# Paged attention on one core: new values written in place by SyncE, gathers ahead on GpSimd, a store amid the page loads, the block table in SBUF

## The chip, the cores and the metric

The kernel runs on one NeuronCore of one Trainium2 chip. The metric is the device time of one execution in microseconds (us). A sequencer feeds each engine: TensorE (PE, with its weight loads PEld), VectorE (DVE), ScalarE (ACT), GpSimd (POOL) and SyncE (SP), which only issues DMAs. All DMAs share 16 DMA engines.

## The reference

```python
# x: (64, 32, 512); HQ = 32 query heads, HK = 8 key heads, D = 128
q, k, v = x @ Wq.T, x @ Wk.T, x @ Wv.T            # per head; q and k: RMS norm, then rotary position
kc = k_cache[block_table].reshape(bsz, 512, HK, D)  # 16 pages of 32 keys for each sequence
vc = v_cache[block_table].reshape(bsz, 512, HK, D)
k_all = jnp.concatenate([kc, k], axis=1)            # 544 keys
v_all = jnp.concatenate([vc, v], axis=1)
scores = jnp.where(valid, einsum(q, k_all) * SCALE, -1e30)
o = einsum(softmax(scores), v_all)
x = x + o @ Wo.T
x = x + base1(x) + lora1(x)                         # then lora2, then base3 + lora3
```

## The kernel before

There are three stages. `project` computes queries, keys and values and writes them to scratch tensors in HBM. `attend` computes the attention of 64 sequences. `finish` applies the output projection and the three adapter layers. The change is in `attend` alone.

In `attend` a unit is one key head with its four query heads, 128 rows (4 heads of 32 tokens), and there are 8 units in a sequence. Each engine walks the 512 units in a software pipeline written by hand (`over_units`, whose loop body is 16 units, thus two sequences). For a unit, ScalarE (L721, `split_high`) and VectorE (L783, `split_low`) split keys and queries into a high and a low part; TensorE multiplies them three ways (L840 to L842, `score`) one step later; VectorE masks and finds the maximum (L793); ScalarE exponentiates (L730); TensorE transposes the probabilities (L856, `turn_probs`) and ScalarE copies them out of PSUM (L737); TensorE multiplies them by four tiles of 128 cached values (L881, `weigh`, three steps after the scores). Four units are a group, half a sequence's output. The 32 new values of a group's four heads are multiplied by a tile of their own (L893, `weigh_new`, in two pairs of heads), and the last of it signals `group_done`. ScalarE then copies the group to `oT` (L751, `group_out`), after the previous store of that half has landed, and SP stores it.

The buffers hold two sequences each (`par`): `kqraw` for raw keys and queries, `v` with four gathered tiles and, as a fifth, the block-diagonal tile of new values, in which row group h holds head h of both halves and the rest is zero. `oT` has one buffer for each half.

SP's order for sequence b (`sequence`) is: queries, keys and 16 pages of b+1 (`load_keys`, L606 to L613, after all splits of b-1); in every second sequence the page numbers of two sequences, from HBM to 32 registers (`fetch_pages`, L601); the new values of b+2 to a staging tile `v_new` (L621, after POOL has used the last ones); for the first eight sequences also an eighth of the key cache to SBUF (L644); and the two halves of the output of b-1 (`store`, L628). From the ninth sequence on, pages come from the cache in SBUF.

POOL's order for sequence b (`gather`) is: wait until the gathers of b-1 have landed; row numbers (L684) and sequence length (L688); mask (L690); wait for group b-2 and for `v_new`; four copies of new values to `v` (L699); four indirect DMAs, one for each tile of 128 value rows of 4 KB (L703). All four count on one semaphore, `v_loaded[par]`, for which TensorE waits whole before its first `weigh` of a sequence.

Of the kernel before, what the change touches and what calls it, by code (L numbers as in the profile page):

```python
# [24 lines left out]
P = 128  # L25
# [463 lines left out]
def attend(nc, ps, a, scratch):  # L489


    with ExitStack() as ctx:
# [26 lines left out]
        kqhi = sb("kqhi", [P, RING, KEYS + P], F32R)  # L519
        kqlo = sb("kqlo", [P, RING, KEYS + P], F32R)  # L520
        v = sb("v", [P, 2, KEY_TILES, HK * D])
        v_new = sb("v_new", [P, 2, HALVES, D])
        key_pos = sb("key_pos", [P, KEYS])
        mask = sb("mask", [P, 2, KEYS])
        seqlen_i = sb("seqlen_i", [P, BATCH], I32)
# [12 lines left out]
        probsT = sb("probsT", [P, 2, GATHERS, P])  # L538
        probsT_new = sb("probsT_new", [P, 2, P])
        oT = sb("oT", [P, HALVES, HALF_HEADS * REP * SEQ])  # L540
        ident = sb("ident", [P, P])
        warm = sb("warm", [P, 1])

        consts_loaded = sem("consts_loaded")
        kcache_loaded = sem("kcache_loaded")
        kq_loaded = [sem("kq_loaded0"), sem("kq_loaded1")]
        v_loaded = [sem("v_loaded0"), sem("v_loaded1")]
        v_new_loaded = [sem("v_new_loaded0"), sem("v_new_loaded1")]
        v_new_placed = sem("v_new_placed")
        o_stored = [sem("o_stored0"), sem("o_stored1")]  # L550
        pool_passed = sem("pool_passed")
        dve_passed = sem("dve_passed")
# [42 lines left out]
        @block.sync  # L595
        def _(sp):
            page = [sp.alloc_register(f"page{j}") for j in range(2 * NPP)]

            def fetch_pages(b):

                sp.load(page, a["block_table"][0:1, bass.ds(NPP * (b + 1), 2 * NPP)])  # L601

            def load_keys(b, par, side, source):

                wait(sp, kq_lo_ready, HK * (b - 1))
                sp.dma_start(kqraw[:, par, NPP + 1:BLOCKS, :, :].rearrange("d g h s -> d (g h s)"),  # L606
                             scratch["q"][bass.ds(b, 1), :, :, :].rearrange("o d h s -> d (o h s)"))\
                  .then_inc(kq_loaded[par], 16)
                sp.dma_start(kqraw[:, par, NPP, :, :], scratch["k"][bass.ds(b, 1), :, :, :]
                             .rearrange("o d h s -> d (o h) s")).then_inc(kq_loaded[par], 16)  # L610
                for j in range(NPP):
                    at = sp.snap(page[NPP * side + j], min_val=0, max_val=PAGES - 1)
                    sp.dma_start(kqraw[:, par, j, :, :], source[:, bass.ds(at, 1), :, :])\  # L613
                      .then_inc(kq_loaded[par], 16)

            def load_new_v(b, par):

                wait(sp, v_new_placed, HALF_HEADS * (b - 1))
                for half in range(HALVES):
                    src = scratch["v"][bass.ds(SEQ * b, SEQ), HALF * half:HALF * half + HALF]  # L620
                    sp.dma_start(v_new[:, par, half, :], src.rearrange("s (h d) -> h s d", h=HALF_HEADS))\  # L621
                      .then_inc(v_new_loaded[par], 16)

            def store(b):
                for half in range(HALVES):
                    heads = slice(HALF_HEADS * REP * half, HALF_HEADS * REP * (half + 1))
                    sp.wait_ge(oT_ready, HALVES * b + half + 1)
                    sp.dma_start(scratch["o"][bass.ds(b, 1), :, heads, :].rearrange("o d h s -> d (o h s)"),  # L628
                                 oT[:, half, :]).then_inc(o_stored[half], 16)

            def is_number(b, *numbers):
                return isinstance(b, int) and b in numbers

            def sequence(b, par, source, cache_part=None):

                if not is_number(b, 0, BATCH - 1):
                    load_keys(b + 1, 1 - par, par, source)
                if par == 1 and not is_number(b, BATCH - 1):
                    fetch_pages(b + 2)
                if not is_number(b, 0, BATCH - 2, BATCH - 1):  # L640
                    load_new_v(b + 2, par)
                if cache_part is not None:
                    pages = slice(PAGES // CACHE_PARTS * cache_part, PAGES // CACHE_PARTS * (cache_part + 1))
                    sp.dma_start(kcache[:, pages, :, :], a["k_cacheT"][:, pages, :, :]).then_inc(kcache_loaded, 16)  # L644
                if not is_number(b, 0):
                    store(b - 1)


            for b in range(2):
                fetch_pages(2 * b - 1)  # L650
                load_new_v(b, b)
                load_keys(b, b, 1 - b, a["k_cacheT"])
            load_new_v(2, 0)
            for b in range(CACHE_PARTS):
                sequence(b, b % 2, a["k_cacheT"], b)
            sp.wait_ge(kcache_loaded, 16 * CACHE_PARTS)
            with sp.Fori(CACHE_PARTS // 2, BATCH // 2 - 1) as i:
                for par in range(2):
                    sequence(sp.snap(2 * i + par), par, kcache)
            sequence(BATCH - 2, 0, kcache)  # L660
            sequence(BATCH - 1, 1, kcache)
            store(BATCH - 1)
            for half in range(HALVES):
                sp.wait_ge(o_stored[half], 16 * BATCH)

        @block.gpsimd
        def _(pool):
# [9 lines left out]
            def gather(i, par):  # L677

                b = 2 * i + par
                if not isinstance(b, int):  # L680
                    b = pool.snap(b)

                wait(pool, v_loaded[1 - par], 16 * GATHERS * (i + par))
                pool.tensor_copy(vrow_now[:, par, :], vrow[:, bass.ds(GATHERS * b, GATHERS)])\  # L684
                    .then_inc(now_ready, 1)


                pool.tensor_copy(seqlen_now[:, par:par + 1], seqlen[:, bass.ds(b, 1)]).then_inc(now_ready, 1)  # L688
                wait_all(pool, pool_passed, (now_ready, 2 * (b + 1)), (scores_masked, HK * (b - 1)))
                pool.tensor_scalar(mask[:, par, :], key_pos[:, :], seqlen_now[:, par:par + 1], MASKED,  # L690
                                   ALU.is_ge, ALU.mult).then_inc(mask_ready, 1)


                wait_all(pool, pool_passed, (mask_ready, b + 1), (group_done, HALVES * (b - 1)),
                         (v_new_loaded[par], 16 * HALVES * (i + 1)))

                for h in range(HALF_HEADS):
                    rows = slice(SEQ * h, SEQ * h + SEQ)
                    pool.tensor_copy(v[rows, par, GATHERS, :].rearrange("s (f c) -> s f c", f=HALVES)  # L699
                                     [:, :, D * h:D * h + D], v_new[rows, par, :, :]).then_inc(v_new_placed, 1)  # L700
                wait_all(pool, pool_passed, (v_new_placed, HALF_HEADS * (b + 1)))
                for j in range(GATHERS):
                    pool.indirect_dma_start(  # L703
                        v[:, par, j, :], None, a["v_rows"],
                        bass.IndirectOffsetOnAxis(ap=vrow_now[:, par, j:j + 1], axis=0))\
                        .then_inc(v_loaded[par], 16)

            gather(0, 0)
            gather(0, 1)
# [118 lines left out]
        def _(pe):  # L828
# [37 lines left out]
            def weigh(i, n):  # L866

                u, par, b_par, half = PAIR * i + n, n % 2, (n // HK) % 2, (n % HK) // HALF_HEADS
                group, place = (PAIR // HALF_HEADS) * i + n // HALF_HEADS, n % HALF_HEADS
                if n % HK == 0:
                    pe.wait_ge(v_loaded[b_par], 16 * GATHERS * (i + n // PAIR + 1))
                    pe.wait_ge(v_new_placed, HALF_HEADS * (2 * i + n // HK + 1))
                if place == 0:
                    wait(pe, oT_ready, group - 1)
                pe.wait_ge(probsT_ready, u + 1)
                for j in range(GATHERS):  # L880
                    last = pe.matmul(ps[:, OUT_BANK + half, P * place:P * place + P],  # L881
                                     v[:, b_par, j, D * (n % HK):D * (n % HK) + D], probsT[:, par, j, :],
                                     start=(place == 0 and j == 0), stop=False)
                last.then_inc(pv_done, 1)

            def weigh_new(i, n, heads):

                group, half = (PAIR // HALF_HEADS) * i + n // HALF_HEADS, (n // HALF_HEADS) % HALVES
                b_par = (n // HK) % 2
                pe.wait_ge(probsT_new_ready, group + 1)  # L890
                for h in heads:
                    cols = slice(HALF * half + D * h, HALF * half + D * h + D)
                    last = pe.matmul(ps[:, OUT_BANK + half, P * h:P * h + P], v[:, b_par, GATHERS, cols],  # L893
                                     probsT_new[:, half, :], start=False, stop=(h == HALF_HEADS - 1))
# [479 lines left out]
```

## Time and profile before

| | us |
|---|---|
| three runs: median (lowest to highest) | 2457.37 (2454.8 to 2462.36) |
| the profiled execution | 2451.69 |
| its span, first to last instruction | 2449.9 |
| TensorE busy | 2316.7 (95%) |
| VectorE, ScalarE, GpSimd busy | 1737.5, 1650.8, 1003.4 |
| mean share of the granted TensorE clock | 0.983 |

The profile is of one execution. PE's busy time counts a pipelined matmul to its modelled end. Idle time of an engine is put down to what released it; "issue" means that the profile shows nothing that was waited for by that very instruction. In the timelines, each row is an instruction or a run of like ones, and the bracket at its end is the idle time of the engine before it, with the releaser.

### The profile page before, as it was taken

How to read it: one execution, taken by the hardware profiler on the slowest of the kernel's cores; microseconds unless marked ns; L12 is line 12 of the kernel's file. 1: busy time of each engine (PE TensorE's matmuls, PEld its weight loads, DVE VectorE, ACT ScalarE, POOL GpSimd, SP SyncE). 2: the span in 40 equal slices, each digit the busy share in tenths (PEclk: the TensorE clock that was granted, in tenths of full speed). 3: DMA queues.
4: the chain of work that ended last, by engine and by line, in shares of the span. 5: the costliest groups of instructions: out<-in, count | busy, mean ns of one | idle time of the engine just before them, and what ended most of it. 6: DMA issues, size and time to landing. Idle time of an engine off the chain costs nothing. (4 is left out here: it accounts for less than half of the span.)

```text
span 2449.9 us, 54024 instructions
## 1 busy us (share of the span) xinstructions
PE 2316.7 (95%) x15264; PEld 2078.5 (85%) x15264; DVE 1737.5 (71%) x3873; ACT 1650.8 (67%) x4618; POOL 1003.4 (41%) x1080
## 2 busy tenths in 40 slices
PE   8999999975999999999999999999996999999998
PEld 7888888855889999999999999999995777777776
DVE  4299999985888999888898889998895322222222
ACT  4488888864787888888888888888885322222221
POOL 0033322324444444444444544444443344444443
PEclk9999999987999999999999999999998999999999
DMA  5234343447998878878788788888876333333331
GB/s 187 91 116 134 113 131 114 117 120 243 312 308 277 291 277 275 292 269 292 274 299 270 271 276 271 298 282 285 272 251 221 116 98 100 95 98 93 102 97 61
DMA packets 418699, 495.29 MB, mean 202 GB/s; under 512 B 35986, under 2 KB 339138, under 8 KB 416068
## 3 DMA queue, kind: packets, MB, share of 16 engines
q1 hardware_dynamic: 372868, 347.19, 43.6%
q0 software_dynamic: 45760, 147.31, 17.5%
q8 instruction: 25, 0.41, 0.1%
q14 instruction: 46, 0.38, 0.0%
HBM read 290.94 MB, written 88.08 MB: 155 GB/s over the span
## 5 line engine op out<-in xcount | busy, mean ns | idle before, releaser
L881 PE MATMUL banks<-a_probsT,a_v 128*128 128x128 f32 x4096 | 546.1, 276 | 36.8 <-DMA a_v<-in_v_rows,a_vrow_now 32.0
L881 PEld LDWEIGHTS banks<-a_probsT,a_v 128*128 128x128 f32 x4096 | 499.2, 192 | 45.5 <-issue 43.5
L783 DVE TENSOR_TENSOR a_kqlo<-a_kqraw,a_kqhi 128x672 fp32r<-128x672 f32 x512 | 438.1, 856 | 36.7 <-ACT a_kqhi L721 36.4
L793 DVE CUSTOM_DVE_ANT_0 a_scores<-banks,a_mask 128x544 f32<-128x544 f32 x512 | 368.1, 719 | 128.3 <-PE banks L842 106.7
L737 ACT COPY a_probsT<-banks 128x512 f32<-128x512 f32 x512 | 301.7, 589 | 152.6 <-PE banks L856 150.9
L721 ACT CAST a_kqhi<-a_kqraw 128x672 fp32r<-128x672 f32 x512 | 381.7, 746 | 24.5 <-DMA a_kqraw<-in_k_cacheT 24.5
L730 ACT ACTIVATE a_probs<-a_scores,a_nmax 128x544 f32<-128x544 f32 x512 | 387.5, 757 | 6.6 <-DVE a_nmax L793 3.9
L840 PE MATMUL banks<-a_kqhi 128*128 128x272 f32 x1024 | 340.5, 333 | 45.5 <-DVE a_kqlo L783 45.4
L703 POOL DMA_INDIRECT a_v<-in_v_rows,a_vrow_now x256 | 273.7, 1069 | 114.8 <-issue 62.3
L856 PE MATMUL banks<-a_ident,a_probs 128*128 128x128 f32 x2048 | 308.8, 273 | 12.4 <-ACT a_probsT L737 12.0
L1091 POOL DMA_INDIRECT f_down<-in_down,f_down_now x192 | 217.4, 1132 | 244.8 <-PE banks L1272 194.9
L481 PE MATMUL banks<-p_wh,p_xh 128*128 128x512 f32 x768 | 300.0, 391 | 7.9 <-DVE p_wl L338 7.9
L481 PE MATMUL banks<-p_wh,p_xl 128*128 128x512 f32 x768 | 299.7, 390 | 0.0
L481 PE MATMUL banks<-p_wl,p_xh 128*128 128x512 f32 x768 | 299.7, 390 | 0.0
L246 POOL TENSOR_TENSOR p_rinv<-p_mean_sq,p_minus_half 128x8 f32<-128x8 f32 x80 | 134.7, 1683 | 400.0 <-DVE p_mean_sq L390 400.0
L842 PE MATMUL banks<-a_kqhi,a_kqlo 128*128 128x272 f32 x1024 | 298.0, 291 | 0.0
L841 PE MATMUL banks<-a_kqlo,a_kqhi 128*128 128x272 f32 x1024 | 297.2, 290 | 0.0
L807 DVE TENSOR_SCALAR a_probs<-a_probs,a_rsum 128x512 f32<-128x512 f32 x512 | 258.9, 506 | 0.0
L856 PEld LDWEIGHTS banks<-a_ident,a_probs 128*128 128x128 f32 x2048 | 243.9, 141 | 15.9 <-issue 15.2
L1230 PE MATMUL banks<-f_woh,f_oh 128*128 128x512 f32 x512 | 227.4, 444 | 22.0 <-DVE f_wol L1198 19.9
L840 PEld LDWEIGHTS banks<-a_kqhi 128*128 128x128 f32 x1024 | 196.6, 192 | 46.4 <-issue 45.4
L288 ACT ACTIVATE p_square<-banks 128x128 f32<-128x128 f32 x640 | 174.5, 320 | 77.0 <-PE banks L481 75.9
(120 smaller groups left out, 4385.5 us busy)
## 6 DMA issues: line engine op xcount, KB each, us to landing
a_kqraw<-a_kcache SPq DMA_DIRECT2D x880, 128.0 KB
q_scratch<-p_xstage SPq DMA_DIRECT2D x128, 256.0 KB, 2.8
a_kqraw<-q_scratch SPq DMA_DIRECT2D x64, 512.0 KB
o_scratch<-a_oT SPq DMA_DIRECT2D x128, 256.0 KB
f_o_raw<-o_scratch SPq DMA_DIRECT2D x128, 256.0 KB
a_kqraw<-in_k_cacheT SPq DMA_DIRECT2D x144, 128.0 KB
p_wraw<-in_w_all SPq DMA_DIRECT2D x12, 1024.0 KB, 5.4
v_scratch<-p_vout SPq DMA_DIRECT2D x32, 256.0 KB, 2.0
```

Source lines behind the costliest of these rows:

```text
L481: last = pe.matmul(ps[:, n % BANKS, :], x_part[:, t // X_TILES, kt, cols], w_part[:, c, kt, :], start=(kt == 0 and x_part is xh and w_part ...
L703: pool.indirect_dma_start(v[:, par, j, :], None, a["v_rows"], bass.IndirectOffsetOnAxis(ap=vrow_now[:, par, j:j + 1], axis=0))\
L721: act.copy(kqhi[:, n % RING, :].rearrange("d (j s) -> d j s", s=PSIZE), kqraw[:, par, :, n % HK, :])\
L730: act.activation(probs[:, n % SLOTS, :], scores[:, par, :], ACT.Exp, bias=nmax[:, par:par + 1], scale=-1.0, accum_out=sums[:, n % 4:n % 4 ...
L737: act.copy(probsT[:, par, :, :].rearrange("k j q -> k (j q)"), ps[:, turn_bank(n), :])\
L783: dve.tensor_tensor(kqlo[:, n % RING, :].rearrange("d (j s) -> d j s", s=PSIZE), kqraw[:, par, :, n % HK, :], kqhi[:, n % RING, :].bitcast ...
L793: dve.tensor_tensor_reduce(scores[:, par, :].rearrange("q (a k) -> q a k", a=2), ps[:, 2 * par:2 * par + 2, 0:HALF_KEYS], mask[:, (n // HK ...
L840: pe.matmul(out, kqhi[:, slot, q_cols], kqhi[:, slot, keys], start=True, stop=False)
L841: pe.matmul(out, kqhi[:, slot, q_cols], kqlo[:, slot, keys], start=False, stop=False)
L842: last = pe.matmul(out, kqlo[:, slot, q_cols], kqhi[:, slot, keys], start=False, stop=True)
L856: last = pe.transpose(ps[:, turn_bank(n), P * j:P * j + P], probs[:, n % SLOTS, P * j:P * j + P], ident[:, :])
L881: last = pe.matmul(ps[:, OUT_BANK + half, P * place:P * place + P], v[:, b_par, j, D * (n % HK):D * (n % HK) + D], probsT[:, par, j, :], s ...
```

## The change

SP now writes the new values straight into the tile `v`, with four DMAs of 32 rows instead of two of 128 into a staging tile, for b+1 instead of b+2, after group b-1 is done. POOL's four copies go, and its wait for the gathers of b-1 becomes one for those of b-2. Each gathered tile has a semaphore of its own, for which TensorE waits just before the first matmul on that tile, and TensorE waits for the new values at the first `weigh_new`. SP stores half 0 of b-1 after the twelfth of the sixteen pages, half 1 where both stood. The block table is loaded to SBUF once, and the page numbers are read from there; SP waits for that transfer and for the zeroing of `v` at the start.

```diff
-        v_new = sb("v_new", [P, 2, HALVES, D])
+        block_table = sb("block_table", [1, NPP * (BATCH + 2)], I32)
...
-        v_loaded = [sem("v_loaded0"), sem("v_loaded1")]
+        v_loaded = [[sem(f"v_loaded{par}_{j}") for j in range(GATHERS)] for par in range(2)]
...
-                sp.load(page, a["block_table"][0:1, bass.ds(NPP * (b + 1), 2 * NPP)])
+                sp.load(page, block_table[0:1, bass.ds(NPP * (b + 1), 2 * NPP)])
...
                 for j in range(NPP):
+                    if j == 3 * NPP // 4 and not is_number(b, 0, 1):
+                        store(b - 2, 0)
...
             def load_new_v(b, par):
 
-                wait(sp, v_new_placed, HALF_HEADS * (b - 1))
-                for half in range(HALVES):
-                    src = scratch["v"][bass.ds(SEQ * b, SEQ), HALF * half:HALF * half + HALF]
-                    sp.dma_start(v_new[:, par, half, :], src.rearrange("s (h d) -> h s d", h=HALF_HEADS))\
-                      .then_inc(v_new_loaded[par], 16)
+                wait(sp, group_done, HALVES * (b - 1))
+                src = scratch["v"][bass.ds(SEQ * b, SEQ), :].rearrange("s (f h d) -> h s f d", f=HALVES, h=HALF_HEADS)
+                for h in range(HALF_HEADS):
+                    rows = slice(SEQ * h, SEQ * h + SEQ)
+                    sp.dma_start(v[rows, par, GATHERS, :].rearrange("s (f c) -> s f c", f=HALVES)
+                                 [:, :, D * h:D * h + D], src[h]).then_inc(v_new_loaded[par], 16)
...
-                if not is_number(b, 0, BATCH - 2, BATCH - 1):
-                    load_new_v(b + 2, par)
+                if not is_number(b, 0, BATCH - 1):
+                    load_new_v(b + 1, 1 - par)
...
                 if not is_number(b, 0):
-                    store(b - 1)
-
-
+                    store(b - 1, 1)
+
+
+            sp.dma_start(block_table[:, :], a["block_table"]).then_inc(block_table_loaded, 16)
+            sp.wait_ge(block_table_loaded, 16)
+            sp.wait_ge(zeroed, 1)
...
-                wait(pool, v_loaded[1 - par], 16 * GATHERS * (i + par))
+                for j in range(GATHERS):
+                    wait(pool, v_loaded[par][j], 16 * i)
...
-                wait_all(pool, pool_passed, (mask_ready, b + 1), (group_done, HALVES * (b - 1)),
-                         (v_new_loaded[par], 16 * HALVES * (i + 1)))
-
-                for h in range(HALF_HEADS):
-                    rows = slice(SEQ * h, SEQ * h + SEQ)
-                    pool.tensor_copy(v[rows, par, GATHERS, :].rearrange("s (f c) -> s f c", f=HALVES)
-                                     [:, :, D * h:D * h + D], v_new[rows, par, :, :]).then_inc(v_new_placed, 1)
-                wait_all(pool, pool_passed, (v_new_placed, HALF_HEADS * (b + 1)))
+                wait_all(pool, pool_passed, (mask_ready, b + 1), (group_done, HALVES * (b - 1)))
...
-                if n % HK == 0:
-                    pe.wait_ge(v_loaded[b_par], 16 * GATHERS * (i + n // PAIR + 1))
-                    pe.wait_ge(v_new_placed, HALF_HEADS * (2 * i + n // HK + 1))
...
                 for j in range(GATHERS):
+                    if n % HK == 0:
+                        pe.wait_ge(v_loaded[b_par][j], 16 * (i + 1))
...
+                if half == 0 and 0 in heads:
+                    pe.wait_ge(v_new_loaded[b_par], 16 * HALF_HEADS * (i + 1))
```

SP, the end of the odd sequence in its loop, before (the last page, then the rest; rows are line, operation, tiles and shape, and the semaphores waited for):

```order
L613 DMA a_kqraw<-a_kcache 128x256
L601 TENSOR_LOAD in_block_table_ptr
L601 ISA
L601 REGISTER_ALU
L601 TENSOR_LOAD in_block_table
L66 REGISTER_ALU
L621 ISA [waits a_v_new_placed]
L621 DMA a_v_new<-v_scratch 128x1x128
...
L628 ISA [waits a_oT_ready]
L628 DMA o_scratch<-a_oT 128x512
```

Both stores stand behind the register loads and the new values. The same place in the changed kernel, from the twelfth page on:

```order
L631 ISA [waits a_oT_ready]
L631 DMA o_scratch<-a_oT 128x512
...
L615 DMA a_kqraw<-a_kcache 128x256
L601 ISA
L601 TENSOR_LOAD a_block_table
L66 REGISTER_ALU
L624 ISA [waits a_group_done]
L624 DMA a_v<-v_scratch 32x2x128
...
L631 ISA [waits a_oT_ready]
L631 DMA o_scratch<-a_oT 128x512
```

One store has moved ahead of the last four pages (L615 stands four times there), the pointer load is gone, and four DMAs of new values (L624) wait for the group.

POOL, the odd sequence in its loop, before:

```order
L684 ISA [waits a_v_loaded0]
L684 COPY a_vrow_now<-a_vrow 128x4
...
L690 TENSOR_SCALAR a_mask<-a_key_pos,a_seqlen_now 128x544 [waits a_scores_masked]
L66 REGISTER_ALU [waits a_mask_ready]
L699 COPY a_v<-a_v_new 32x2x128 [waits a_group_done,a_v_new_loaded1]
L699 COPY a_v<-a_v_new 32x2x128 x3
L66 REGISTER_ALU
L703 DMA a_v<-in_v_rows,a_vrow_now 128x1024 [waits a_v_new_placed]
L703 DMA a_v<-in_v_rows,a_vrow_now 128x1024 x3
```

The same turn in the changed kernel:

```order
L693 ISA [waits a_v_loaded1_2,a_v_loaded1_3,a_v_loaded1_1,a_v_loaded1_0]
L693 COPY a_vrow_now<-a_vrow 128x4
...
L699 TENSOR_SCALAR a_mask<-a_key_pos,a_seqlen_now 128x544 [waits a_scores_masked]
L66 REGISTER_ALU [waits a_mask_ready]
L705 DMA a_v<-in_v_rows,a_vrow_now 128x1024 [waits a_group_done]
L705 DMA a_v<-in_v_rows,a_vrow_now 128x1024 x3
```

The first wait names the buffer's own semaphores (1), no longer those of the sequence before (0), and nothing stands between the wait for the group and the gathers.

## Rows read from the trace of the kernel before

**Rows 1.** The page, DMA busy tenths in 40 equal slices of the span.

```profile
DMA  5234343447998878878788788888876333333331
```

**Rows 2.** Timeline of VectorE: start us, us, engine, line, operation; first split of sequence 35.

```profile
1272.67 0.85 DVE L783 TENSOR_TENSOR a_kqlo<-a_kqraw,a_kqhi 128x672 fp32r<-128x672 f32 x1
```

**Rows 3.** Busy time in stretches: stretch, us, engines' busy us, granted clock, DMA share, GB/s.

```profile
577.00:766.56 189.56, 171.81 (x1396) 168.47 (x1396) 153.07 (x424) 148.66 (x315) 82.36 (x97) 0.96 0.87 295
766.56:1822.88 1056.32, 1023.49 (x8752) 1014.00 (x8750) 935.64 (x2593) 917.64 (x1945) 495.96 (x593) 1.00 0.83 281
1568.32:1606.08 37.76, 37.57 (x325) 37.17 (x324) 34.62 (x97) 33.78 (x73) 17.71 (x22) 1.00 0.86 289
1450.06:1461.00 10.94, 10.81 (x93) 10.44 (x91) 9.51 (x28) 9.46 (x21) 2.69 (x3) 1.00 0.98 347
708.80:718.00 9.20, 8.64 (x59) 8.46 (x60) 6.04 (x18) 6.40 (x14) 3.54 (x4) 0.81 0.86 274
```

**Rows 4.** Waits of PEld, us, times, longest: 766.56 to 1822.88, then 577 to 766.56.

```profile
PEld banks L881 <- issue: 34.3, 34, 2.8
PEld banks L856 <- issue: 7.9, 13, 1.0
...
PEld banks L881 <- issue: 9.2, 7, 2.0
PEld banks L856 <- issue: 7.3, 3, 3.0
```

**Rows 5.** Timeline of POOL, sequences 34 to 36.

```profile
1264.06 0.66 POOL L684 COPY a_vrow_now<-a_vrow 128x4 int32 x1 [8.62 <-DMA a_v<-in_v_rows,a_vrow_now]
...
1267.50 2.44 POOL L699 COPY a_v<-a_v_new 32x256 f32<-32x256 f32 x4 [0.28 <-POOL a_mask L690]
1270.76 1.38 POOL L703 DMA_INDIRECT a_v<-in_v_rows,a_vrow_now  x1 [0.82 <-POOL a_v L699]
...
1274.97 0.94 POOL L703 DMA_INDIRECT a_v<-in_v_rows,a_vrow_now  x1 [0.30 <-issue]
1283.02 0.19 POOL L684 COPY a_vrow_now<-a_vrow 128x4 int32 x1 [7.11 <-DMA a_v<-in_v_rows,a_vrow_now]
...
1304.55 0.19 POOL L684 COPY a_vrow_now<-a_vrow 128x4 int32 x1 [9.83 <-DMA a_v<-in_v_rows,a_vrow_now]
```

**Rows 6.** Timeline of TensorE, around the first value product of two sequences.

```profile
1283.28 1.06 PE L881 MATMUL banks<-a_probsT,a_v 128*128 128x128 f32 x8
1284.18 0.61 PE L893 MATMUL banks<-a_probsT_new,a_v 128*128 128x128 f32 x4
...
1304.72 1.13 PE L881 MATMUL banks<-a_probsT,a_v 128*128 128x128 f32 x8 [2.56 <-DMA a_v<-in_v_rows,a_vrow_now]
```

**Rows 7.** Timeline of ScalarE, half 0 of the output in sequences 34 and 35.

```profile
1259.69 0.59 ACT L751 COPY a_oT<-banks 128x512 f32<-128x512 f32 x1 [1.30 <-DMA o_scratch<-a_oT]
...
1278.01 0.57 ACT L751 COPY a_oT<-banks 128x512 f32<-128x512 f32 x1
```

**Rows 8.** Instructions of L601 and L621: duration in ns, min/median/max, first and last start.

```profile
L601 SPq TENSOR_LOAD <-in_block_table_ptr x33: 877/1300/3393, 552.0 to 1795.9; - x33
L601 SPq TENSOR_LOAD <-in_block_table x33: 3397/3522/3983, 552.9 to 1797.4; - x33
...
L621 SPq DMA_DIRECT2D a_v_new<-v_scratch x128: 534/610/1061, 556.9 to 1801.9; - x128
```

**Rows 9.** Timeline of SP's issues in sequence 35.

```profile
1271.41 0.35 SPq L606 DMA_DIRECT2D a_kqraw<-q_scratch  x1
...
1272.46 11.39 SPq L613 DMA_DIRECT2D a_kqraw<-a_kcache  x16
1289.11 1.47 SPq L621 DMA_DIRECT2D a_v_new<-v_scratch  x2
1290.88 0.96 SPq L628 DMA_DIRECT2D o_scratch<-a_oT  x2
```

**Rows 10.** DMA issues: engine, count, KB each, median us to landing.

```profile
a_page_of_row<-in_page_of_row POOLq DMA_DIRECT2D x1, 128.0 KB, 2.3
```

More of the change, by code:

```diff
@@ L545, in attend @@
         kcache_loaded = sem("kcache_loaded")
+        block_table_loaded = sem("block_table_loaded")
         kq_loaded = [sem("kq_loaded0"), sem("kq_loaded1")]
-        v_loaded = [sem("v_loaded0"), sem("v_loaded1")]
+        v_loaded = [[sem(f"v_loaded{par}_{j}") for j in range(GATHERS)] for par in range(2)]
         v_new_loaded = [sem("v_new_loaded0"), sem("v_new_loaded1")]
-        v_new_placed = sem("v_new_placed")
         o_stored = [sem("o_stored0"), sem("o_stored1")]
@@ L616, in load_new_v, with store @@
             def load_new_v(b, par):
-                wait(sp, v_new_placed, HALF_HEADS * (b - 1))
-                for half in range(HALVES):
-                    src = scratch["v"][bass.ds(SEQ * b, SEQ), HALF * half:HALF * half + HALF]
-                    sp.dma_start(v_new[:, par, half, :], src.rearrange("s (h d) -> h s d", h=HALF_HEADS))\
-                      .then_inc(v_new_loaded[par], 16)
[L624 to L629, printed above, removed]
+                wait(sp, group_done, HALVES * (b - 1))
[4 more added lines that the diff above has]
+                                 [:, :, D * h:D * h + D], src[h]).then_inc(v_new_loaded[par], 16)
+            def store(b, half):
+                heads = slice(HALF_HEADS * REP * half, HALF_HEADS * REP * (half + 1))
+                sp.wait_ge(oT_ready, HALVES * b + half + 1)
+                sp.dma_start(scratch["o"][bass.ds(b, 1), :, heads, :].rearrange("o d h s -> d (o h s)"),
+                             oT[:, half, :]).then_inc(o_stored[half], 16)
             def is_number(b, *numbers):
@@ L637, in sequence @@
                     load_keys(b + 1, 1 - par, par, source)
+                if is_number(b, BATCH - 1):
+                    store(b - 1, 0)
                 if par == 1 and not is_number(b, BATCH - 1):
                     fetch_pages(b + 2)
-                if not is_number(b, 0, BATCH - 2, BATCH - 1):
-                    load_new_v(b + 2, par)
+                if not is_number(b, 0, BATCH - 1):
+                    load_new_v(b + 1, 1 - par)
                 if cache_part is not None:
@@ L652, in _ @@
                 load_keys(b, b, 1 - b, a["k_cacheT"])
-            load_new_v(2, 0)
             for b in range(CACHE_PARTS):
@@ L661, in _ @@
             sequence(BATCH - 1, 1, kcache)
-            store(BATCH - 1)
+            for half in range(HALVES):
+                store(BATCH - 1, half)
             for half in range(HALVES):
@@ L705, in gather @@
                         bass.IndirectOffsetOnAxis(ap=vrow_now[:, par, j:j + 1], axis=0))\
-                        .then_inc(v_loaded[par], 16)
+                        .then_inc(v_loaded[par][j], 16)
             gather(0, 0)
```

## The prediction

> **What bounds the kernel now.** I read four things in this order: the page's slices, the busy times of chosen stretches, the waits of TensorE's weight loads, and the timelines of POOL, TensorE and SP inside two sequences. Attention fills slices 10 to 31 of the page. The 16 DMA engines are seven to nine tenths busy in nearly all of them, and in no other stage [rows 1], so every transfer that moves may collide with another. I mark a sequence by the first of its eight residual subtractions on VectorE (L783), and call that time W. One such row, 1272.67, opens sequence 35 [rows 2], which the timelines below show.
>
> Of the stretches [rows 3], the first holds nine sequences (189.56 us, 21.1 each: the stage that also copies the key cache to SBUF), the second 54 (1056.32 us, 19.56 each), and the third two neighbours without a stall, 37.76 us, 18.88 each, in which TensorE is busy 37.57 us. So 18.88 is what TensorE's own work asks for, and anything over it is a stall. The reader is to see that VectorE (34.62) and ScalarE (33.78) have 3 to 4 us to spare per pair, so neither stops TensorE at 18.88.
>
> The stalls stand in the waits of the weight loads [rows 4]. They are labelled "issue", since the matmul of the same line waits for the semaphore. In the 54 sequences, 34.3 us lie before L881 (probabilities times values, by value tile) and 7.9 us before L856 (the transposes); in the first nine, 9.2 and 7.3.
>
> **Where L881's stall is from.** On POOL [rows 5] one turn of the loop is 1264.06 to 1283.02, 18.96 us, and it closes on itself: POOL may only begin sequence b when the four gathers of b-1 have landed. It then spends 0.66 on row numbers, some 2 on the mask (from there to 1267.50), 2.44 on four copies of the new values, 0.82 on a wait for them, and about 5 us on four issues, the last ending at 1275.91; the landing is seen 7.11 us later, the next one 9.83 after its last issue. That turn is as long as TensorE's 18.88, so every slower landing goes straight into TensorE. [Rows 6] show both outcomes. At 1283.28 (W + 10.6) TensorE finds its values; a sequence later it gets them at 1304.72, 21.44 us on instead of 18.88, after 2.56 us idle.
>
> **Where L856's stall is from.** ScalarE copies half 0 of the output only when the last store of that half has landed: 1.30 us lost at 1259.69 [rows 7]. SP issued that store late. In the odd sequence it first loads the block table from HBM into registers, 1.30 for the pointer and 3.52 for 32 registers [rows 8], and only then issues new values and stores [rows 9]: its pages end at 1283.85, its stores start at 1290.88.
>
> **The change, part by part.**
>
> *Gathers first.* Four copies (2.44) and their wait (0.82) leave POOL, 3.3 us a sequence. More important, the wait for the gathers of b-1 becomes one for those of b-2, long landed. The gathers of b+1 then start when group b-1 is done. That is the second pair of L893, at 1284.18 plus 0.61, W + 12.1 [rows 6]. Four issues 1.4 us apart, with 0.94 for the last, end at about W + 17.4, which is 12.1 us ahead of their first use, at W + 18.88 + 10.6 = W + 29.5. Today's landings take 7.1 to 9.8 us after the last issue [rows 5], so 2.3 to 5 us are in hand, and the one semaphore per tile adds the 4.2 us between the first and the last issue for tile 0. They also fall after SP's pages, not across the start of them. I count L881's stall gone.
>
> *A store amid the pages.* Half 0 of b-1 is in SBUF at 1278.58, W + 5.9 [rows 7]. SP reaches page 12 at about W - 1.3 + 1.1 + 12 x 0.71 = W + 8.3 [rows 9]; it need not wait, with 2.4 us in hand. The four pages behind it go 0.6 us later. The store lands a good 10 us before its buffer is wanted. L856's stall goes.
>
> *Block table in SBUF.* The pointer load (1.30) goes for certain. What 32 registers cost from SBUF no row shows. The lower end is a register move per value, about 1 us, the upper end today's 3.52; I take 2.0, nearer the lower, since HBM's round trip is what leaves. The trace's 3.52 for 32 is 0.11 us a register. The Trainium skill ("Runtime: NRT & Kernel Launch", Instruction fetch mechanics) puts register loads at about 200 ns each even in bulk, which would be 6.4 us here; the trace has half, and the trace decides.
>
> *New values by SP.* Two issues become four per sequence. The pair takes 1.47, and singles 0.53 to 1.06 with a median of 0.61 [rows 8, 9]. With the register work, 0.8 each, thus 6.4 us in two sequences against 3.5. The same 128 KB move. They wait for group b-1 (W + 12.1), and SP comes there at about W + 12; behind that wait stand the second store and the next keys, which can't start before W + 17.3 anyway. TensorE needs the values 15 us later.
>
> *SP as a whole*, for two sequences: queries, keys and pages 2 x 12.44 = 24.9; four stores at 0.63 with their register work, 2.5; new values 6.4; registers 2.0; 0.7 allowed for the loop's branch. That is 36.5 us against 37.76. SP has 1.3 us to spare in a pair, so it is the next bound, and a near one.
>
> *The start.* The table's transfer and its wait (2.3 as the row-number table takes [rows 10], and 0.5 to issue) and two more issues (1.3) are added; the pointer (1.3) and about 1.3 of the register load leave. First keys come 1.5 us later. The wait for zeroed values costs nothing, since filling them is VectorE's first work of the stage, done while the table flies. On TensorE, three more semaphore waits a sequence stand before matmuls that follow anyway: nothing.
>
> **The sum.** The 54 sequences: 1056.3 - 54 x 18.88 = 36.8 us. That agrees with the 34.3 + 7.9 idle, of which a part is taken up later. The first nine: 9 x 18.88 would be 169.9, but DMA sets a floor. They move 295 GB/s x 189.56 us = 55.9 MB, 6.2 MB each; the fullest stretch gave 347 GB/s at a share of 0.98, which is 17.9 us, and an even 320 is 19.4. I take 19.4, so 189.6 - 174.6 = 15, less 1 for the unevenness, 14. Part of it is the clock. After the 3.0 us stall before L856 the granted clock of the next 9.20 us is 0.81 [rows 3, 4]: a stretch at the lower of the levels 1.2 and 2.4 GHz, which goes with the stall. Start: -1.5. Left-over stalls in odd sequences, where SP ends 1 us late: -2. Total 36.8 + 14 - 1.5 - 2 = 47.3, say 47. The profiled execution took 2451.69, so it becomes 2404.7. It lies 5.7 us under the median of the three runs, 2457.37, which becomes **2410**.
>
> **The rivals.**
>
> A. *SP takes part of it back.* If the load keeps 3.5 us, or the four issues take 0.9 each, the pair on SP is 38.0 to 38.4 and the keys come late in every even sequence. 27 pairs at up to 0.64 us lose 17: **2427**. For: the budget above. Against: issues of this tile had a median of 0.61.
>
> B. *The gathers still land late.* DMA is the scarce thing and the same bytes fly. Then only the stores' share comes, 7.9 + 7.3 = 15: **2442**. For: 0.83 busy in the mean. Against: the two clean sequences had 0.86, and 289 GB/s.
>
> C. *Nothing moves*, because stalls reappear elsewhere at the same length: **2457**.
>
> D. *Slower: SP becomes the bound above today's pace.* Place: the four issues of new values in SP's loop. It decides from a pair above 2 x 19.56 = 39.1 us, which is 1.13 us per issue; the longest today is 1.06. At 1.2 the pair is 39.7, 27 x 0.6 = 16 us more than now: **2473**. A rule of the Trainium skill speaks for it ("DMA: Bandwidth & Descriptors", Rules for kernel authors): join small transfers, as those under 64 KB pay mostly overhead, and these go from 64 to 32 KB. What the trace shows is that the overhead is the 0.6 us of SP, and the budget holds it.
>
> E. *More.* Nine first sequences reach 18.9 too and nothing is left over: 2451.69 - 57, median **2400**.
>
> **The numbers.** Forecast 0.62, A 0.14, B 0.08, C 0.04, D 0.06, E 0.06. The range reaches from E to B's near side, 2397 to 2437. The forecast's own is 2401 to 2421. About 0.3% (7 us) is what a measurement can tell: faster by more 0.90, within it 0.04, slower 0.06.
>
> **What would show it.** Right: POOL's wait for gathers at L684 (503.3 us) is replaced by one for L893; the last gather of a turn is issued near W + 17; idle before L881 and L856 falls from 59 us to under 8; pairs of sequences take 37.8; the granted clock shows no dip from 700 to 720 us. For A or D: ScalarE waits for keys at its L721 line, and SP shows no wait before its queries. For B: TensorE still waits for the gathered values, in tile 3. The prediction is wrong if the 1245.9 us from the first sequence's start to the last's (189.56 + 1056.32) shrink by less than 30 or if the projection or the last stage changes by over 3 us.

## The result, and the profile after

The changed kernel takes 2395.42 us (median of 4 runs, 2392.99 to 2396.41) against 2457.36: ratio 0.9744, 95% interval 0.9727 to 0.9761. It is 62 us faster. The forecast was 2410, range 2397 to 2437, so the gain was a third larger than forecast and the median lies 1.6 us under the range. The profiled execution took 2392.99, 58.7 us less than the profiled one of before.

The busy times in stretches of the changed kernel. The stretches are, as in [rows 3], the first nine sequences, the other 54, and a pair of neighbours (stretch, us, busy us of PE, PEld, DVE, ACT, POOL, granted clock, DMA share, GB/s); the last row is inside sequence 8:

```profile
580.92:753.83 172.91, 165.60 (x1405) 164.55 (x1405) 154.91 (x424) 147.85 (x314) 52.08 (x56) 0.97 0.93 320
753.83:1765.07 1011.24, 1010.64 (x8739) 1010.67 (x8739) 945.96 (x2592) 916.16 (x1946) 354.26 (x376) 1.00 0.86 292
1253.00:1290.40 37.40, 37.40 (x326) 37.40 (x325) 35.02 (x97) 33.90 (x73) 13.00 (x14) 1.00 0.86 295
...
735.00:753.00 18.00, 13.12 (x114) 12.88 (x112) 10.86 (x31) 9.37 (x22) 4.51 (x6) 0.95 0.91 309
```

The reader is to see that TensorE is busy for 1010.64 of 1011.24 us, so next to no stall is left in the 54 sequences. A pair takes 37.40 us, not 37.76 (the pair shown is measured from the sixth subtraction of sequence 35 to that of 37). The first nine took 16.7 us less than before although one of them, the last, has a hole.

The waits of the weight loads over the whole kernel, to be laid beside [rows 4] (us, times, longest):

```profile
PEld banks L842 <- issue: 50.9, 1, 50.9
...
PEld banks L882 <- issue: 6.5, 1, 6.5
```

The first is TensorE's wait for the first keys of the stage. What was 34.3 and 9.2 us before the value product is the second, one wait. It is no gather's: TensorE's own row puts it down to ScalarE's copy of the probabilities, and ScalarE, which splits keys before it copies, waits for keys there:

```profile
753.05 0.75 ACT L723 CAST a_kqhi<-a_kqraw 128x672 fp32r<-128x672 f32 x1 [7.85 <-DMA a_kqraw<-a_kcache]
```

The hole also costs clock. TensorE has stood idle for 6.3 us, and in the next 11.17 us, the first part of sequence 9, the granted clock is 0.82:

```profile
753.83:765.00 11.17, 10.57 (x77) 10.60 (x78) 9.66 (x25) 9.83 (x22) 2.17 (x1) 0.82 0.64 213
```

POOL's timeline, beside [rows 5] (start us, us, engine, line, operation, idle before it and its releaser). Sequence 35 starts at 1241.30 here:

```profile
1254.22 1.02 POOL L705 DMA_INDIRECT a_v<-in_v_rows,a_vrow_now  x1 [8.63 <-PE banks L896]
...
1258.04 0.93 POOL L705 DMA_INDIRECT a_v<-in_v_rows,a_vrow_now  x1 [0.30 <-issue]
```

The gathers of sequence 36 are released by the last matmul of sequence 34's second group, at W + 12.9, and the last of them is issued by W + 17.7. SP, beside [rows 8] and [rows 9]:

```profile
L601 SPq TENSOR_LOAD <-a_block_table x33: 1875/2093/2108, 552.8 to 1738.9; - x33
...
L624 SPq DMA_DIRECT2D a_v<-v_scratch x256: 563/593/704, 554.9 to 1760.5; - x128
```

```profile
1241.44 7.93 SPq L615 DMA_DIRECT2D a_kqraw<-a_kcache  x12
1249.65 0.36 SPq L631 DMA_DIRECT2D o_scratch<-a_oT  x1
1250.16 2.45 SPq L615 DMA_DIRECT2D a_kqraw<-a_kcache  x4
1255.14 2.97 SPq L624 DMA_DIRECT2D a_v<-v_scratch  x4
1258.37 0.37 SPq L631 DMA_DIRECT2D o_scratch<-a_oT  x1
1259.43 0.35 SPq L606 DMA_DIRECT2D a_kqraw<-q_scratch  x1
```

The table's load takes 2.09 us for 32 registers, the issues 0.59 each, and the next queries go out at 1259.43, 0.7 us before sequence 36 starts; in the kernel before they went out at 1292.54, 1.1 us after sequence 36 had started at 1291.47.

### The profile page after: what moved, and what is told of

It reads as the page before. It is cut to its first block and busy times, and to the rows that moved or that the text cites. A ratio compares the mean times of both kernels' runs of the same rounds, so it can differ in the third digit from the quotient of the medians.

```text
span 2391.2 us, 53986 instructions
## 1 busy us (share of the span) xinstructions
PE 2295.1 (96%) x15264; PEld 2069.8 (87%) x15264; DVE 1749.1 (73%) x3873; ACT 1646.7 (69%) x4618; POOL 832.6 (35%) x824
## 3 DMA queue, kind: packets, MB, share of 16 engines
q0 software_dynamic: 45760, 147.31, 18.7%
## 5 line engine op out<-in xcount | busy, mean ns | idle before, releaser
L705 POOL DMA_INDIRECT a_v<-in_v_rows,a_vrow_now x256 | 259.6, 1014 | 598.1 <-PE banks L896 536.0
L723 ACT CAST a_kqhi<-a_kqraw 128x672 fp32r<-128x672 f32 x512 | 381.3, 745 | 34.3 <-DMA a_kqraw<-in_k_cacheT 26.5
L809 DVE TENSOR_SCALAR a_probs<-a_probs,a_rsum 128x512 f32<-128x512 f32 x512 | 253.9, 496 | 0.0
```

Of the source, the lines that this page charges most:

```text
L723: act.copy(kqhi[:, n % RING, :].rearrange("d (j s) -> d j s", s=PSIZE), kqraw[:, par, :, n % HK, :])\
```

## The experiments

Ratios are to the kernel before on the same chip. The four chips of the experiments ran the kernel before at medians of 2447 to 2450 us; on one of them the changed kernel was taken again. Times of stretches and waits are from one profiled execution each.

> The changed kernel once more, as the base on this chip: ratio to the kernel before 0.973 to 0.978.

It was at 2394.21, ratio 0.9776 (0.9745 to 0.9807), and that is what the experiments are laid beside.

**The three parts, alone and in pairs.** The change has a table part (T), a store part (S) and a gather part (G: new values by SP, no copies on POOL, a semaphore per tile). Six runs, the kernel before and the changed kernel make all eight combinations.

T alone, on the kernel before:

```diff
-                sp.load(page, a["block_table"][0:1, bass.ds(NPP * (b + 1), 2 * NPP)])
+                sp.load(page, block_table[0:1, bass.ds(NPP * (b + 1), 2 * NPP)])
```

> The kernel before with the block table in SBUF, nothing else. Theory (three stalls of different causes): SP gets 1.3 + 3.5 - 2.1 = 2.7 us back in each odd sequence, so the store of half 0 is issued that much earlier and ScalarE's 20.6 us of waits for it fall to under 8; the idle time before the transposes (15.2 us) falls likewise, that before L881 (43.5) stays or grows. Time 5 to 12 us less: ratio 0.995 to 0.998. Rival (SP is not on the path at all): ratio 1.000. Rival (SP's load is what all of it hangs on): ratio below 0.985.

S alone:

```diff
                 for j in range(NPP):
+                    if j == 3 * NPP // 4 and not is_number(b, 0, 1):
+                        store(b - 2, 0)
```

> The kernel before with the store of half 0 after the twelfth page, nothing else. Theory: ScalarE's 20.6 us of waits for the store and the 15.2 us idle before the transposes go, but POOL's closed turn of 19 us keeps the sequences at its pace, so L881's 43.5 us stay or grow and only 5 to 15 us are won, ratio 0.994 to 0.998. Rival (independent terms that add): the full 15 us and more with the clock, ratio 0.992 or less.

G alone (the changed kernel with T and S taken back):

> The changed kernel without the store amid the pages and without the table in SBUF: the new values by SP, the gathers without copies, a semaphore per tile. Theory: L881's idle time goes (43.5 to under 5), L856's stays at 15 or grows, since SP has 2.9 us more in a pair and its stores come later still; SP's pair would be 24.9 + 2.5 + 6.4 + 5.3 + 0.7 = 39.8 us against TensorE's 37.4, so SP sets the pace: 19.9 us a sequence in the steady part, ratio 0.995 to 1.01. Rival (SP's issues overlap its other waits, the budget is too careful): ratio 0.980 to 0.985.

T and S together, without G:

> The kernel before with the block table in SBUF and the store of half 0 amid the pages, POOL's copies and closed turn kept. Theory (the even sequences lost their time because SP, late by the register load, sent its pages while the gathers had to land): the table alone cures that, the store adds nothing: ratio to the kernel before 0.984 to 0.989 as with the table alone, idle before L881 about 24 us. What then remains to the changed kernel, 15 us or so, is the gathers' part. Rival (the store was hidden by the register load and now shows): ratio 0.980.

The changed kernel without S, then without T:

```diff
-                    if j == 3 * NPP // 4 and not is_number(b, 0, 1):
-                        store(b - 2, 0)
...
+                    store(b - 1, 0)
                     store(b - 1, 1)
```

> The changed kernel with both stores behind the new values again. Theory: with the table in SBUF the store of half 0 is issued by W+17 in time for its buffer, 8 us before it is wanted: ratio as the changed kernel's, 0.974 to 0.978. Rival (SP's order matters, four issues of new values stand ahead of the store): ScalarE waits for the store again, more than 5 us in all, ratio 0.980 or more.

> The changed kernel with the block table read from HBM. Theory: SP's pair is 24.9 + 2.5 + 6.4 + 5.3 + 0.7 = 39.8 us against TensorE's 37.4, so SP sets the pace at 19.9 us a sequence, ScalarE waits for keys in the even ones by over 50 us in all, and the 54 sequences take 1074 us: ratio 1.00 to 1.01. Rival (the store amid the pages frees ScalarE, so part is won): ratio 0.99.

| parts | ratio | 95% interval | 54 sequences, us | idle before the value product, whole kernel, us |
|---|---|---|---|---|
| none | 1 | | 1056.3 | 43.5 |
| T | 0.9865 | 0.9838 to 0.9891 | 1031.1 | 24.1 |
| S | 0.9995 | 0.9976 to 1.0014 | 1055.8 | 51.6 |
| G | 1.0135 | 1.0108 to 1.0162 | 1077.5 | 45.0 |
| T, S | 0.9906 | 0.9883 to 0.9928 | 1051.1 | 38.4 |
| G, S | 1.0077 | 1.0049 to 1.0105 | 1074.9 | 53.2 |
| G, T | 0.9800 | 0.9773 to 0.9827 | 1009.9 | 2.2 |
| G, T, S | 0.9776 | 0.9745 to 0.9807 | 1010.9 | one wait, above |

The parts do not add. G alone is slower than before, and with the table it gives nearly the whole. The direction was foreseen from SP's budget: its pair without the table was put at 39.8 us, thus 19.9 a sequence, and 54 sequences took 1077.5, which is 19.95. ScalarE's waits in that kernel show which wait took the gathers' place:

```profile
ACT a_kqhi L716 <- DMA a_kqraw<-a_kcache: 64.9, 17, 7.5
```

That 19.95 meets 19.9 so closely is in part luck. In these 54 sequences SP itself waits 25.3 us for other engines, so its own pair takes about 39.0 us, and the rest of the time comes on top: the granted clock is 0.97, and TensorE is busy 1035.64 us where the changed kernel has 1010.64. Two things expected of G alone also failed. The ratio of 1.0135 lies above 0.995 to 1.01. And the idle time before the value product, expected under 5 us, stayed at 45.0; its cause is another, since TensorE's own rows put it down to ScalarE's copies, which come after the late keys:

```profile
PE banks L875 <- ACT a_probsT L732: 42.7, 11, 6.0
```

What was not foreseen is T: the smallest edit won 35 us by itself (2411.85 against 2446.83), where 5 to 12 were expected, and the idle time before the value product, which was to stay or grow, fell from 43.5 to 24.1. Its stretches, as in [rows 3]:

```profile
575.13:746.04 170.91, 165.85 (x1396) 163.72 (x1396) 153.85 (x425) 148.74 (x315) 79.68 (x94) 0.98 0.95 321
746.04:1777.10 1031.06, 1016.96 (x8751) 1011.06 (x8749) 938.23 (x2594) 916.02 (x1945) 504.17 (x595) 1.00 0.84 288
```

The 54 sequences win 25.3 of the 45.1 us that the whole change wins there. The first nine win 18.6, no less than the 16.7 of the whole change. In the waits of its weight loads, over the 54 sequences, the transposes have no row left and the value product keeps 19.3 us of 34.3:

```profile
PEld banks L885 <- issue: 19.3, 25, 1.5
```

S alone won nothing, where 5 to 15 us were expected, though it took all of ScalarE's waits for the store and all of the idle time before the transposes: the idle time before the value product rose over the whole kernel from 43.5 (34.3 and 9.2 in [rows 4]) to 51.6 in its place. T with S was expected to keep T's 0.984 to 0.989 and lost part of it: 2426.47 us against 2416.59 for the table alone on the same chip (the run g1_twice below). In its even sequences the last page goes out 0.9 us later than with the table alone, and the gathers are seen landed at W + 11.2 and not W + 10.7. That the store among the pages does this through the gathers is a reading of these numbers and was not tested. In the changed kernel S is worth 6 us at most: without it ScalarE waits 9.9 us for stores, in 7 places, all in the first nine sequences, the 54 take as long as with it, and the ratio intervals overlap.

**Why the table alone won so much.** I measured, over the even sequences from 14 to 60 of each trace, where SP's first page stands after W, when POOL sees the gathers landed, and how long a sequence takes. Before: W + 2.25, W + 11.6 and 20.12 us; the odd ones W - 0.1, W + 10.4, and 19.10. With the table alone the even ones are as the odd: W - 0.1, W + 10.7, 19.06. So the difference of even and odd goes with SP being late by the HBM load. Is it SP's time, or the HBM read? A first attempt loaded the registers twice from SBUF.

> The kernel with the table alone in SBUF, with the registers loaded twice in a row, 2.1 us more of SP's time in each odd sequence and no HBM access. Theory (SP's time is what the register load costs): its two loads of 4.2 us stand for the 4.8 of before, so most of the win goes: even sequences take 19.8 to 20.1 us again, ratio to the kernel before 0.994 to 1.000. Rival (what costs is the read from HBM beside the DMAs, not the time on SP): ratio stays at 0.987.

The second load doesn't stand in the kernel that ran (its trace has 33 loads, as the other), so this run is the table alone once more, and tells only that the first result repeats: 0.9864 (0.9830 to 0.9899). The second attempt:

```diff
                 sp.load(page, block_table[0:1, bass.ds(NPP * (b + 1), 2 * NPP)])
+                for _ in range(44):
+                    sp.sem_inc(idled, 1)
```

> The kernel before with the table in SBUF, and 44 increments of an idle semaphore on SP behind each register load, at some 60 to 75 ns each 2.6 to 3.3 us, so that SP is as long busy there as with the HBM load, without one. Theory (SP's time makes the even sequences' pages start 2 us late and the gathers land late): pages of the even sequences start at W+2 again, they take 19.9 to 20.2 us, ratio to the kernel before 0.995 to 1.003. Rival (the HBM read is what costs): ratio 0.985 to 0.989 as with the table alone.

Ratio 0.9996 (0.9979 to 1.0014): all of the gain is gone, with no read from HBM in the loop. Its SP rows:

```profile
1283.16 11.54 SPq L618 DMA_DIRECT2D a_kqraw<-a_kcache  x16
1300.28 1.47 SPq L626 DMA_DIRECT2D a_v_new<-v_scratch  x2
```

Load and increments fill the 5.6 us from 1294.70 to 1300.28, where the load from HBM filled 5.3 (1283.85 to 1289.11). Pages start at W + 2.5 in the even sequences again, POOL sees the gathers landed at W + 11.9, and the weight loads of its 54 sequences wait again, which settles it as SP's time:

```profile
PEld banks L888 <- issue: 46.4, 38, 3.0
PEld banks L863 <- issue: 9.8, 10, 2.1
```

(This profiled execution was the longest of its eleven, 2467.71 us against a median of 2447.79, so its sizes are above the median's; its even sequences take 20.67 us, over the 19.9 to 20.2 expected.)

**Inside the gather part.** POOL's wait for b-1 put back:

```diff
                 for j in range(GATHERS):
-                    wait(pool, v_loaded[par][j], 16 * i)
+                    wait(pool, v_loaded[1 - par][j], 16 * (i + par))
```

> The changed kernel with POOL waiting for the gathers of b-1 again before it begins b (four semaphores instead of one); the copies stay away. Theory 1 (the 3.3 us of copies were what closed the turn): the gathers of b land by W(b)+6 at the latest, the row numbers and the mask take 3 us and the wait for the group at W+12.1 ends last as in the changed kernel: ratio to it within 0.3%, ratio to the kernel before 0.974. Theory 2 (the wait for b-1 is what matters, as the prediction put it): idle before L881 comes back by over 15 us, ratio to the kernel before 0.980 or more.

0.9767 (0.9742 to 0.9791): nothing comes back. POOL waits for landings again and then, in 54 places, for the group as well, which ends last:

```profile
POOL a_vrow_now L693 <- DMA a_v<-in_v_rows,a_vrow_now: 483.6, 63, 10.8
...
POOL a_v L705 <- PE banks L896: 186.8, 54, 10.0
```

POOL sees the gathers landed at W + 6.3 to W + 6.8. So the wait for b-1 doesn't close the turn once POOL's 3.3 us of copies are gone. The converse, the open wait with the copies kept, wasn't tried. TensorE waiting for all four tiles at once:

> The changed kernel with TensorE waiting for all four gathered tiles before the first matmul of a sequence. Theory: the last gather is issued at W+17 and needed at W+29.5, landings take 7 to 10 us, so all four are there anyway: ratio to the kernel before as the changed kernel's, 0.974 to 0.978. Rival (the semaphore per tile carries part of the win): idle before L881 back by over 10 us, ratio 0.980.

0.9777 (0.9761 to 0.9793): the semaphore per tile is worth nothing here, the gathers are all there. By elimination, what G wins beside T is the move of the new values from POOL's copies to SP's DMAs; no run has that move alone.

**SP's budget.** Each new-value DMA cut in two, 16 KB each:

```diff
-                    sp.dma_start(v[rows, par, GATHERS, :].rearrange("s (f c) -> s f c", f=HALVES)
-                                 [:, :, D * h:D * h + D], src[h]).then_inc(v_new_loaded[par], 16)
+                    for f in range(HALVES):
+                        cols = slice(HALF * f + D * h, HALF * f + D * h + D)
+                        sp.dma_start(v[rows, par, GATHERS, cols], src[h][:, f, :])\
+                          .then_inc(v_new_loaded[par], 16)
```

> The changed kernel with the new values in eight DMAs of 16 KB a sequence instead of four of 32 KB. Theory (SP's budget): a pair is 36.5 + 8 x 0.74 = 42.4 us against TensorE's 37.4, so SP sets 21.2 us a sequence, the 54 sequences take 1145 us instead of 1011, and the kernel is slower than before: ratio 1.02 to 1.03. Rival (issues of smaller DMAs are shorter, and SP has more room than the budget says): ratio 0.98 to 1.00.

0.9780 (0.9749 to 0.9810), the same as the changed kernel: this expectation failed. The issue of one is 0.32 us and no longer 0.59:

```profile
L626 SPq DMA_DIRECT2D a_v<-v_scratch x512: 315/316/622, 555.1 to 1763.5; - x171
```

Eight take 3.86 us where four took 2.97, so 0.9 us more a sequence. SP had just that. What it waits for in the 54 sequences, in the changed kernel and then here:

```profile
SPq L606 <- DVE a_kqlo L785: 32.6, 28, 1.3
SPq L624 <- PE banks L896: 6.5, 16, 0.7
SPq L631 <- ACT a_oT L753: 2.3, 2, 1.8
...
SPq L606 <- DVE a_kqlo L787: 1.0, 3, 0.4
SPq L626 <- PE banks L898: 0.9, 2, 0.7
SPq L633 <- ACT a_oT L755: 0.2, 1, 0.2
```

From 41.4 us of waiting 2.1 are left, so by this budget SP is all but the bound here. The pages now start at W + 2.0 in the even sequences, nearly as late as in the kernel before, and nothing is lost. The gathers have room: with POOL's wait put back, above, they were seen landed at W + 6.3 to W + 6.8, not W + 10.4 to W + 11.6 as before. So late pages cost time only where gathers are awaited as closely as they were in the kernel before. What halved is a dimension of the pattern (rows of two pieces became rows of one) with the bytes; which of the two counts was not separated. But pages of 128 KB take 0.33 us when they come from HBM, so bytes alone don't set it.

**The late start and sequence 8.** Two holes of the changed kernel, each with a repair:

```diff
             gather(0, 0)
+            for j in range(GATHERS):
+                pool.wait_ge(v_loaded[0][j], 16)
             gather(0, 1)
```

> The changed kernel with POOL waiting for the gathers of sequence 0 before it prepares those of sequence 1, at the start only. Theory (the first keys came 6 us later into the stage because a second set of gathers, 2 MB, flies beside them): the first split comes 4 us earlier than in the changed kernel, 25 to 26 us after the stage's start instead of 30.5; time 3 to 4 us less. Rival (the table's transfer and the two more issues of new values are what delays it): no change.

```diff
             for b in range(CACHE_PARTS):
                 sequence(b, b % 2, a["k_cacheT"], b)
+            for b in range(CACHE_PARTS, CACHE_PARTS + 2):
+                sequence(b, b % 2, a["k_cacheT"])
             sp.wait_ge(kcache_loaded, 16 * CACHE_PARTS)
```

> The changed kernel with sequences 8 and 9 written out, so that the pages of 9 and 10 still come from HBM and SP waits for the key cache in SBUF two sequences later. Theory (the 25.7 us of sequence 8 are SP's 7 us wait for the last eighth of the cache in front of the next keys): sequence 8 falls from 25.7 to 18.7 us and 9 from 19.9 to 18.8, SP's wait at the cache's line is under 1 us, time 7 to 8 us less. Rival (the HBM side is what is short there): the long sequence moves to 9 or 10 and nothing is won.

> Both of these together. Theory: they are in different places and add: 11 to 12 us less than the changed kernel, ratio to the kernel before 0.970. Rival: one takes the other's room, under 8 us.

All three went the theories' way. The first split comes 24.9 us after the stage's first instruction, not 30.5, and the kernel takes 2390.56. Sequence 8 falls from 25.7 to 18.6 us and 9 from 19.9 to 18.8: 2386.50. Both: **2380.53, ratio 0.9719 (0.9702 to 0.9735)**, some 14 us under the changed kernel's 2394.21 on another chip, a little more than the 11 to 12 expected. It is faster than both kernels. The wait of the changed kernel that the second repair removes, in SP's rows:

```profile
SPq L664 <- DMA a_kcache<-in_k_cacheT: 7.0, 1, 7.0
```

The first nine and the other 54 sequences with both repairs:

```profile
575.94:741.73 165.79, 163.83 (x1396) 162.87 (x1396) 154.73 (x425) 148.62 (x315) 56.14 (x61) 0.98 0.97 336
741.73:1751.88 1010.15, 1010.15 (x8751) 1010.15 (x8750) 945.73 (x2594) 915.82 (x1945) 352.51 (x376) 1.00 0.87 294
```

TensorE has no idle time in the second row, and the DMA engines are at 0.97 in the first. Holding the first gathers as well until the first keys are there:

> The version with both repairs, and POOL holding the gathers of sequence 0 until its keys have landed. Theory (the first gathers also share the engines with the first keys): first split 3 to 5 us earlier in the stage, but TensorE then waits for the first values, so 0 to 3 us less than that version in all. Rival: the wait for values takes more than the keys give, 2 to 6 us more.

2382.58, ratio 0.9722 (0.9693 to 0.9752). The first split comes another 5 us earlier (20.0 us into the stage), and sequence 0 takes 21.98 us and not 16.05: nothing is won.

## Why the prediction was wrong

Its direction held, and so did its step that the gathers would start when group b-1 is done and all be there in time. The size was short by 15 us, and the stalls were put down to the wrong parts. Term by term, span against span:

- *The 54 sequences*: forecast 36.8 less 2 left over, measured 45.1. This is the step that failed: "two neighbours without a stall, 37.76 us". They were not without one. In the waits of that very stretch ScalarE waits 0.6 us for a store and the weight loads 0.3 and 0.3, and a pair without any takes 37.40. The error of 0.18 us a sequence is 9.7 us over 54. The row itself had part of the sign: TensorE was busy 37.57 of 37.76. The 2 us set aside for keys that come late were not needed: SP's pages start at W + 0.5 in the even sequences, and ScalarE waits for no keys there. The 1.4 us that the stretch takes over 27 pairs of 37.40 are mostly sequence 9, at 19.9 us, behind the hole and with the granted clock at 0.82.
- *The first nine*: forecast 14, measured 16.7, by another way. The floor I set by DMA (19.4 us a sequence) does not exist: sequences 1 to 7 take 18.7, and with sequence 8 repaired all nine run at 336 GB/s. What stands in its stead is SP's 7.0 us wait for the last eighth of the key cache, ahead of the next keys. The trace before has that wait too (7.7 us at L657), hidden there behind the other stalls. A wait that costs nothing today was not on my list. The dip of the granted clock from 700 to 720 us is gone (1.00), as forecast; one behind sequence 8's hole has come in its place.
- *The start*, from the stage's first instruction to its first split: forecast -1.5, measured -5.5 (25.0 us before, 30.5 after). I counted the table's transfer and the issues and left out what POOL would do once free: the second set of gathers, 2 MB, now flies beside the first keys. Holding it back brings the first split to 24.9 us again.
- *The rest of the span*: the attention stage began 1.5 us earlier in this execution, which the change doesn't touch, and all behind the start of the last sequence took 0.9 less. Sum 45.1 + 16.7 - 5.5 + 1.5 + 0.9 = 58.7.
- *From the span to the median*: I carried the 5.7 us between the profiled execution of before and its median over unchanged. The changed kernel's is 2.4 us under its own median; that is the other 3.3 of the 62.

The attribution was wrong where it mattered for learning. The prediction gave L881's stall to POOL's closed turn and L856's to late stores, as two things with two cures. POOL's turn is real, and removing its copies leaves no stall. But the larger part of the win came from SP. Late by the HBM load, it sent its pages while the gathers had to land, and the table alone took back 35 us, where the whole change wins some 55 us (2394.21 against 2449.44). SP's budget, the ground of rivals A and D, was a little high: 2.0 us for the load measured 2.09, but 36.5 for the pair measured about 35.9 (1011.24 us less 41.4 of waiting, over 27 pairs), and 39.8 without the table measured about 39.0. In rival A, issues of 0.9 us each would have made the pair 37.3 us by that budget and not 38.0, so that condition alone was none. Put at its own price, the load from HBM was the difference between 0.9776 and 1.0077. The semaphore per tile, counted as extra margin, was not needed, and the wait for b-2 instead of b-1, called the more important part, was not. With each of them put back at no cost, the copies that left POOL are what remains of the gather part.

Two statements of the Trainium skill can be laid beside this. It puts a register load at about 200 ns even in bulk ("Runtime: NRT & Kernel Launch", Instruction fetch mechanics). The traces disagree: 32 registers took 3.52 us from HBM, 0.11 each (a median of 4.03 in G alone), and 2.09 from SBUF, 0.065 each. It advises joining small transfers ("DMA: Bandwidth & Descriptors", Rules for kernel authors). Going from four of 32 KB to eight of 16 KB a sequence cost no time here (0.9776 and 0.9780), but took 0.9 us of SP a sequence, the last that SP had.

## What to carry to other kernels

Before a stretch is taken as the floor, ask the waits of that stretch: the floor multiplies by every turn of the loop. Sum an issuing queue's work per turn as an engine's, since a queue that is two microseconds late can move its transfers onto others that are closely awaited, and the stall is then booked to those. And where a change frees an engine, follow what it starts next in the first turns, when other transfers still have nothing to hide behind.

## What the runs showed of the hardware

Loading 32 registers on SP takes 3.52 us from HBM in the kernel before, with 1.30 for the pointer (4.03 and 0.85 in G alone), and 2.09 from SBUF. The issue of a DMA of 32 rows of two 512-byte pieces takes 0.59 us and of one piece 0.32. The DMA engines held 336 GB/s at a share of 0.97 over 166 us while TensorE was busy for all but 2 of them.
